# Node stages of a four-layer graph network: spline clip on ScalarE, ball sums in the product loop, normalisation and tables as one pipeline, output by blocks

### What is the reference?

```python
def _layernorm(x, axis=-1, eps=1e-05):
    m = jnp.mean(x, axis=axis, keepdims=True)
    v = jnp.var(x, axis=axis, keepdims=True)
    return (x - m) / jnp.sqrt(v + eps)
...
    x = _layernorm(x + _L0_gnn_ref(...))   # mean of x[src] per dst, then two 256x256 products
    x = _layernorm(x + _L1_gnn_ref(...))   # msg = (edge_attr @ We.T + b) * h[src]; agg = segment_sum(msg)
                                           # silu(agg) @ base.T + einsum('nik,oik->no', b_splines(agg), scaled_w)
    x = _layernorm(x + _L2_gnn_ref(...))   # hyperbolic ball: logmap, segment_sum, expmap, mobius_matvec, relu
    x = _layernorm(x + _L3_gnn_ref(...))   # below
    return x

    # layer 3
    core = jnp.maximum(ei @ W1 + b1, 0.0) @ W2 + b2
    gate = jax.nn.sigmoid(ei @ Wg + bg)
    agg = jax.ops.segment_sum(gate * core, dst, num_segments=x.shape[0])
    out = agg + x
    out = (out - mu) * jax.lax.rsqrt(var + EPS) * gamma + beta
```

### Which lines change?

Mean stage: `average(w + 2)` goes ahead of `take(w)`. Spline stage: the far clip becomes a ScalarE Relu of 2 - d, GpSimd's cube goes to VectorE, and VectorE's order is cubes, next clip, combine, take. Ball stage: the bias scalars are computed first; the sums with the bias and the squared norms (formerly ScalarE) become VectorE reductions three blocks behind in the product loop; arrival, normalisation, transposes, products and stores run as one pipeline over blocks; GpSimd copies x into `k.agg`, which was set to zero before. Gate edge stage: GpSimd adds beta to `k.xs` behind its gathers. Last stage: four groups of five blocks, ScalarE normalises, each block is stored by itself. `layernorm`, `project` and `finish` go away.

```diff
@@ nodes_mean, vector @@
                 for w in range(W + 3):
+                    if w + 2 < W:
+                        average(w + 2)
                     if w < W:
                         take(w)
                     if 3 <= w:
                         table_row(w - 3)
-                    if w + 2 < W:
-                        average(w + 2)
@@ nodes_spline @@
-                def cube_far(w):
-                    pool.wait_ge(far_sq, w + 1)
-                    nc.gpsimd.tensor_tensor(sq[:, w % 2, :, :], sq[:, w % 2, :, :], far[:, w % 2, :, :], ALU.mult).then_inc(far_cubed, 1)
...
+                def reach(w):
+                    act.wait_ge(dist_in, w + 1)
+                    wait(act, far_cubed, w - 1)
+                    F(far[:, w % 2, :, :], dist[:, w % 2, :, :], ACT.Relu, bias=two[:, 0:1], scale=-1.0).then_inc(far_in, 1)
...
                 for w in range(W):
-                    if w + 1 < W:
-                        distances(w + 1)
+                    distances(w)
+                    silu(w)
+                    reach(w)
                     squares(w)
-                    silu(w)
...
-                    V.tensor_scalar(far[:, w % 2, :, :], near[:, w % 2, :, :], 2.0, 2.0, ALU.min, ALU.subtract).then_inc(far_in, 1)
...
+                def cubes(w):
                     dve.wait_ge(near_sq, w + 1)
                     V.scalar_tensor_tensor(sqn[:, w % 2, :, :], sqn[:, w % 2, :, :], 4.0, near[:, w % 2, :, :], ALU.mult, ALU.mult).then_inc(near_cubed, 1)
+                    dve.wait_ge(far_sq, w + 1)
+                    V.tensor_tensor(sq[:, w % 2, :, :], sq[:, w % 2, :, :], far[:, w % 2, :, :], ALU.mult).then_inc(far_cubed, 1)
...
-                for w in range(W + 2):
+                for w in range(W + 1):
+                    if w < W:
+                        cubes(w)
                     if w + 1 < W:
                         clip(w + 1)
-                    if 1 <= w <= W:
-                        combine(w - 1)
-                    if 2 <= w:
-                        take(w - 2)
                     if w < W:
-                        cube_near(w)
+                        combine(w)
+                    if 1 <= w:
+                        take(w - 1)
@@ nodes_ball, vector @@
+                def sums(w):
                     dve.wait_ge(mx_in, w + 1)
...
+                    V.tensor_tensor_reduce(out=njunk[:, w % 2, :], in0=mx[:, w, :], in1=mx[:, w, :], scale=1.0, scalar=0.0,
+                                           op0=ALU.mult, op1=ALU.add, accum_out=S["mxn2"][:, w:w + 1]).then_inc(mxn2_in, 1)
+
+                for w in range(W + 3):
+                    if w < W:
+                        moved(w)
+                    if 3 <= w:
+                        sums(w - 3)
...
-                link(V.memset(k.agg[:, :, :], 0.0))
+                    V.bn_stats(k.stats[:, w, :], k.xs[:, w, 0:D]).then_inc(stats_in, 1)
+                    dve.wait_ge(stats_in, w + 1)
+                    V.bn_aggr(mv[:, w, :], k.stats[:, w, :]).then_inc(var_in, 1)
+
+                def scale(w):
+                    dve.wait_ge(lroot_in, w + 1)
+                    V.reciprocal(rstd[:, w:w + 1], rstd[:, w:w + 1]).then_inc(rec_in, 1)
+                    dve.wait_ge(rec_in, w + 1)
+                    V.scalar_tensor_tensor(shift[:, w:w + 1], mv[:, w, 0:1], -1.0, rstd[:, w:w + 1], ALU.mult, ALU.mult).then_inc(shift_in, 1)
+
+                def table_row(w):
+                    dve.wait_ge(lmult, w + 1)
+                    wait(dve, stored[w % 4], w // 4 * 16)
+                    V.tensor_tensor(made[:, w % 4, :], lprod[w % 2][:, :], k.b13[:, :], ALU.add).then_inc(made_in, 1)
+
+                for w in range(W + 4):
+                    if w < W:
+                        arrive(w)
+                    if 4 <= w:
+                        table_row(w - 4)
+                    if w < W:
+                        scale(w)
@@ nodes_ball, scalar @@
-                        square_sum(w - 1, prod[(w - 1) % 2][:, 0:D], "mxn2").then_inc(mx_in, 1)
...
+                for w in range(W + 2):
+                    if w < W:
+                        act.wait_ge(var_in, w + 1)
+                        function(rstd[:, w:w + 1], mv[:, w, 1:2], ACT.Sqrt, bias=eps[:, 0:1]).then_inc(lroot_in, 1)
+                    if 1 <= w <= W:
+                        act.wait_ge(shift_in, w)
+                        function(k.xs[:, w - 1, 0:D], k.xs[:, w - 1, 0:D], ACT.Identity, bias=shift[:, w - 1:w], scale=rstd[:, w - 1:w]).then_inc(normed, 1)
+                    if 2 <= w:
+                        act.wait_ge(lturned, w - 1)
+                        wait(act, lmult, w - 3)
+                        function(lnT[:, (w - 2) % 2, :, :], lturn[(w - 2) % 2][:, 0:DC, :], ACT.Copy).then_inc(lcopied, 1)
@@ edges_gate, gpsimd @@
+                for w in range(W):
+                    nc.gpsimd.tensor_tensor(k.xs[:, w, 0:D], k.xs[:, w, 0:D], k.beta[:, :], ALU.add)
@@ nodes_gate, vector: layer(g), for each group of Q = 5 blocks @@
+                    link(V.reciprocal(rstd[0][:, part(g)], rstd[0][:, part(g)]))
+                    for w in range(g * Q, (g + 1) * Q):
+                        link.count(V.scalar_tensor_tensor(k.agg[:, w, 0:D], k.agg[:, w, 0:D], mv[0][:, w, 0:1], k.gamma[:, :], ALU.subtract, ALU.mult))
+                    for n, w in enumerate(range(g * Q, (g + 1) * Q)):
+                        link.wait(Q - 1)
+                        link.count(V.scalar_tensor_tensor(k.agg[:, w, 0:D], k.agg[:, w, 0:D], rstd[0][:, w:w + 1], k.xs[:, w, 0:D], ALU.mult, ALU.add))
...
+                stats(0, 0, var_in)
+                for g in range(NQ):
+                    if g + 1 < NQ:
+                        stats(g + 1, 0, var_in)
+                    layer(g)
+                    stats(g, 1, var2_in)
+                    if g:
+                        last_scale(g - 1)
+                last_scale(NQ - 1)
@@ nodes_gate, sync @@
                 for w in range(W):
+                    rows = min(P, N - w * P)
+                    sp.wait_ge(normed, w + 1)
+                    sp.dma_start(k.out[w * P:w * P + rows, :], k.agg[0:rows, w, 0:D]).then_inc(out_stored, 16)
```

More of the change, by code:

```diff
@@ L620, in _ @@
                     sp.wait_ge(stored[b], W // 4 * 16)
[L623 to L652, removed]
@@ L655, in project @@
[L655 to L715, removed]
@@ L851, in nodes_spline @@
         junk = tmp("n1_junk", [P, 2, D])
+        two = tmp("n1_two", [P, 1])
+        dist = tmp("n1_dist", [P, 2, NB, D])
         near = tmp("n1_near", [P, 2, NB, D])
@@ L880, in distances @@
                     act.wait_ge(turned, w + 1)
-                    wait(act, near_cubed, w - 1)
+                    wait(act, near_in, w - 1)
+                    wait(act, far_in, w - 1)
                     for n in range(NB):
-                        last = F(near[:, w % 2, n, :], turn[w % 4][:, 0:D], ACT.Abs, bias=centre[:, n:n + 1], scale=2.0)
+                        last = F(dist[:, w % 2, n, :], turn[w % 4][:, 0:D], ACT.Abs, bias=centre[:, n:n + 1], scale=2.0)
                     last.then_inc(dist_in, 1)
[L886 to L891, removed]
                 def silu(w):
@@ L914, in _ @@
                 V = nc.vector
+                V.memset(two[:, :], 2.0)
                 link(V.memset(eps[:, :], LN_EPS))
@@ L937, in combine @@
                     wait(dve, multiplied, w - 1)
-                    V.tensor_tensor(basis[:, w % 2, :, :], sqn[:, w % 2, :, :], sq[:, w % 2, :, :], ALU.subtract).then_inc(basis_in, 1)
+                    V.tensor_tensor(basis[:, w % 2, :, :], sqn[:, w % 2, :, :], sq[:, w % 2, :, :], ALU.add).then_inc(basis_in, 1)
                 def take(w):
@@ L1320, in nodes_ball @@
         part = tmp("n2_part", [P, 2, D])
+        bjunk = tmp("n2_bjunk", [P, D])
+        mjunk = tmp("n2_mjunk", [P, 2, D])
+        njunk = tmp("n2_njunk", [P, 2, D])
+        eps = tmp("n2_eps", [P, 1])
+        mv = tmp("n2_mv", [P, W, 2])
+        rstd = tmp("n2_rstd", [P, W])
+        shift = tmp("n2_shift", [P, W])
+        lnT = tmp("n2_lnT", [P, 2, DC, P])
+        made = tmp("n2_made", [P, 4, 2 * D])
+        lturn = [ctx.enter_context(nc.psum_tensor(f"n2_lturn{b}", [P, 4, P], FP32)) for b in range(2)]
+        lprod = [ctx.enter_context(nc.psum_tensor(f"n2_lprod{b}", [P, 2 * D], FP32)) for b in range(2)]
+        (mb_in, mxn2_in, stats_in, var_in, lroot_in, rec_in, shift_in, normed, lturned, lcopied, lmult, made_in) = (
+            sem("n2_" + n) for n in ("mb_in", "mxn2_in", "stats_in", "var_in", "lroot_in", "rec_in", "shift_in", "normed", "lturned", "lcopied",
+                                     "lmult", "made_in"))
+        stored = [sem(f"n2_stored{b}") for b in range(4)]
         S = {n: tmp("n2_" + n, [P, W]) for n in (
@@ L1324, in nodes_ball @@
         bs = {n: tmp("n2_b" + n, [P, 1]) for n in ("n2", "n", "t", "y2")}
-        turn = [ctx.enter_context(nc.psum_tensor(f"n2_turn{b}", [P, D], FP32)) for b in range(2)]
```

(191 more changed lines are left out.)

32 lines of the change are left out of this document (14 added, 18 removed).

### What does the profiler show before the change?

One profiled execution on the slowest core, in us unless ns is written; L12 is line 12 of the kernel. 1 busy time (PEld: TensorE's weight loads), 2 busy tenths in 40 slices (PEclk: granted clock), 3 DMA queues, 4 the chain that ended last, 5 costly groups with the idle time before them and its releaser, 6 DMA issues. The chain is left out here.

```text
span 4590.3 us, 99719 instructions
## 1 busy us (share of the span) xinstructions
PE 3851.5 (84%) x19982; PEld 3233.1 (70%) x19983; DVE 3076.5 (67%) x10002; ACT 1584.7 (35%) x4816; POOL 2686.4 (59%) x2791
## 2 busy tenths in 40 slices
PE   5999999889999999565777777753899999999993
PEld 4777777667777777454566666631799999999992
DVE  4444444446655655776777777765688888888887
ACT  0000000020000000443455555563455555555551
POOL 5777777637777777333777777710444444444441
PEclk7999999999999999787899999986999999999996
DMA  6888888637777777001434443300566666666662
GB/s 200 237 235 234 236 235 236 183 97 232 232 229 231 233 229 232 16 0 42 107 106 106 106 107 106 106 18 32 160 171 171 172 171 172 171 171 171 172 171 61
DMA packets 457139, 722.55 MB, mean 157 GB/s; under 512 B 76309, under 2 KB 347549, under 8 KB 456997
## 3 DMA queue, kind: packets, MB, share of 16 engines
q0 software_dynamic: 149696, 437.90, 35.5%
q1 hardware_dynamic: 259493, 239.79, 17.2%
q10 hardware_dynamic: 47808, 43.54, 2.7%
HBM read 664.35 MB, written 56.57 MB: 157 GB/s over the span
## 5 line engine op out<-in xcount | busy, mean ns | idle before, releaser
L357 POOL DMA_INDIRECT l_rows<-p_table,l_idx x664 | 630.3, 949 | 650.4 <-ACT l_idx L348 546.1
L348 ACT ACTIVATE l_idx<-src_t 128x2 int32 (+1 forms) x1341 | 264.3, 198 | 1527.9 <-DVE l_msg L798 774.8
L357 POOL DMA_INDIRECT l_rows<-x_table,l_idx x672 | 637.5, 949 | 249.2 <-issue 175.2
L357 POOL DMA_INDIRECT l_rows<-h_table,l_idx x664 | 645.3, 972 | 216.6 <-issue 171.3
L357 POOL DMA_INDIRECT l_rows<-in_x,l_idx x664 | 630.3, 949 | 219.5 <-issue 187.7
L364 DVE TENSOR_SCALAR l_hot<-iota,rel_t 128x128 f32<-128x128 f32 (+1 forms) x2672 | 675.6, 302 | 58.0 <-issue 50.7
L372 DVE TENSOR_TENSOR agg<-agg,l_seg 128x257 f32 (+1 forms) x1332 | 554.1, 416 | 181.8 <-issue 133.6
L1726 PE MATMUL l_p_core<-w,l_hidT 128*128 128x256 f32 x2656 | 627.0, 379 | 0.0
L1295 PE MATMUL l_seg<-l_scaled,l_hot 128*128 128x257 f32 x1344 | 390.7, 416 | 203.9 <-DVE agg L372 154.4
L1726 PEld LDWEIGHTS l_p_core<-w,l_hidT 128*128 128x128 f32 x2656 | 503.5, 190 | 66.5
L459 PE MATMUL l_prod<-we,l_attr 128*128 128x256 f32 x1992 | 485.8, 380 | 4.9 <-DMA l_attr<-in_ea 4.9
(11 more groups left out here) (325 smaller groups left out, 7861.3 us busy)
## 6 DMA issues: line engine op xcount, KB each, us to landing
l_attr<-in_ea SPq DMA_DIRECT2D x664, 192.0 KB
l_attr<-in_ea SPq DMA_DIRECT2D x666, 64.0 KB
e_table<-l_made ACTq DMA_DIRECT2D x332, 128.0 KB
l_made<-e_table SPq DMA_DIRECT2D x332, 128.0 KB
l_rows<-x_table,l_idx POOLq DMA_INDIRECT x672, 2.8
l_rows<-in_x,l_idx POOLq DMA_INDIRECT x664
l_rows<-h_table,l_idx POOLq DMA_INDIRECT x664
l_rows<-p_table,l_idx POOLq DMA_INDIRECT x664
```

The costliest lines, as they stand in the source:

```text
L348: nc.scalar.activation(idx[:, j, :], table_cols(k.src_t, u), ACT.Copy).then_inc(idx_set, 1)
L357: nc.gpsimd.indirect_dma_start(rows[:, j, e, :], None, table, bass.IndirectOffsetOnAxis(idx[:, j, e:e + 1], 0)).then_inc(gathered[j], 16)
```

### What were the times without the change?

| | value |
|---|---|
| time, median of 3 | 4591.09 us |
| profiled execution: time, span | 4592.09 us, 4590.3 us |
| busy: PE, DVE, ACT, POOL | 3851.5, 3076.5, 1584.7, 2686.4 us |
| mean node stage | about 905 to 1000 us of the span; TensorE idle 0.77 us a block before the transposes of `n_mean` |
| spline stage | about 1846 to 2130 us; TensorE's granted clock 0.84 of full |
| its two clips (L926, L928), GpSimd cube (L868) | 1.09 us each, 4.41 us |
| its take (L942, L944, L946) | start to the next instruction 1.01 to 1.07 us |
| ball stage, product loop | ends at 3087.3 us; then 4.2 us until the bias sums can start (table loads of 1.28 us), 7 us of sums (L1420) |
| ball stage, arrival to the last table row | 3136.8 to 3226.5 us; in `project` one block each 2.68 us |
| last stage with `finish` | 4517.2 to 4590.3 us; output DMA issued at 4579.74 |

### What was predicted before the run?

Edge stages keep their instructions, so gains were summed over five places where node work changes, the spline block bounded by engine sums: 95 + 14 + 14 + 31 + 25 - 3 = 176 us gone, likeliest 4415 us, range 4388 to 4450.

### Faster or slower?

Faster: a run takes 3.9% less time than it did.

The changed kernel takes 4412.26 us (median of 4 runs, 4407.12 to 4421.9) against 4591.08 us: ratio 0.9614, 95% interval 0.9596 to 0.9631. That is 179 us less; 176 were forecast.

A forecast was written before the change was run, and what follows sets the result against it.

The forecast's parts named there:

- two rows, equal shapes with 5.79 and 1.99 us: Spline stage: the combine takes 5.79 us, a same-shape cube 1.99, read as slowed by GpSimd's 4.41 us cube beside it.
- the six terms: Whole kernel: spline 95, mean 14, ball 14, ball pipeline 31, last stage 25, less 3 for beta adds; 176 us gone.
- Spline stage, 95 us gone at 8.9 us a block: Spline stage: a block falls from 13.63 to 8.9 us, 20 x 4.7 = 95 us gone.
- Ball table pipeline, "2.8 us a block": Ball arrival, normalisation and tables: 89.7 us in series become one pipeline at 2.8 us a block, 59 us; 31 gone.
- Ball product loop, bias scalars and sums, 14 us gone: Ball stage: one ScalarE reduction less per block; 4.2 us loads, 7 us sums leave path; loads return at start; 14 gone.
- Mean stage, "0.77 us a block": Mean stage: TensorE's 0.77 us wait per block for the average goes, since the average comes first; 14 us gone.
- Last stage, 25 us gone: Last stage: beta, residual add and last normalisation leave VectorE, only last blocks' output stays behind; 73 to 48 us.
- GpSimd's beta adds, 3 us back: Edge loop: GpSimd's beta adds beside it may slow VectorE, giving 3 us back.
- The strongest way to slower: New handshakes run in series: spline block 15.4 us (+35), ball pipeline 5 us a block (+10); 4636 us; slower 0.015.

### Why was the prediction right, and which steps missed?

The forecast was 4415 us, 176 less; measured were 4412.26 us, 179 less. **The main cause is that VectorE no longer waits for GpSimd in the spline stage.** In the old kernel GpSimd cubed one 128x1792 tile per block (4.41 us) while VectorE combined two others. The combine took 5.79 us, and takes 2.02 in the changed kernel. With that cube alone moved to VectorE, in the otherwise old kernel, the time fell by 72 of the 179 us. With an unrelated GpSimd multiplication of a scratch tile put beside the new loop, a VectorE operation of 2.02 us took 5.00 and the kernel 44 us more. The forecast read the same from two rows, equal shapes with 5.79 and 1.99 us, and that reading is now shown.

The Trainium skill, page SBUF — State Buffer, section Who interferes with whom, says that a VectorE instruction with two SBUF inputs contends with a GpSimd instruction that reads SBUF, and that whichever comes second is blocked until the first has finished. The trace agrees: in the old kernel the combine began at 2006.24 us, 0.50 us after GpSimd's cube, and ended at 2012.03, 1.88 us after the cube's end at 2010.15, and alone it takes 2.02.

```profile
2005.74 4.41 POOL L868 TENSOR_TENSOR n_sq<-n_sq,n_far 128x1792 f32<-128x1792 f32 x1 [8.98 <-ACT n_sq L889]
```

That the total came within 3 us is partly luck, since five of the six terms were off by 5 to 12 us and the errors cancelled. The spline stage and the table pipeline were tested by kernels of their own; the accounts of the mean stage, the ball product loop and the last stage are read from stage lengths and waits alone.

- *Spline stage, 95 us gone at 8.9 us a block*: 83 us. The old block took 13.07 us on average over the loop; 13.63 was the steady block, multiplied by 20 though the first and last blocks differ. The new one took 9.05 us, close to 8.9, but for another reason, and that is luck: the forecast took the largest of three engines' sums, TensorE's 9.3 us "less at full clock", and what holds the block is a ring. ScalarE cannot write a silu row before the product of two blocks earlier has freed the buffer, and TensorE cannot multiply before the basis that comes behind that row. From silu row to the end of its product the chain is 17.2 us long at full clock, so two buffers allow a block each 8.62 us. In the later blocks every second product took 7.70 to 8.00 us instead of 6.31 (in one of them the granted clock was 0.51 for the first 3 us), and a block took 9.39. With a third silu buffer the block fell to 7.80 us, ScalarE's own work, and the kernel took 22 us less, 4395.82 us.
- *Ball table pipeline, "2.8 us a block"*, 31 us gone: the size was wrong, 42.7 us. A block takes 1.94 us. The 2.8 came from the old 2.68 us, taken for TensorE's pace because it was busy in 46.74 of the 89.7 us. But 0.71 us of each old block was TensorE waiting for ScalarE's copy of the rows it had just transposed. With TensorE transposing a block ahead in the old kernel, the block fell to 1.96 us and the stage by 14.0 us. The other 28.7 us of the 42.7 were not tested alone. Nearly all of them lie ahead of the first table row, which came 37.8 us after the first arrival before and 9.7 after: arrival, the zeroing of `k.agg` (4.34 us on VectorE) and the normalisation of all blocks stood in line there. In the new loop VectorE and TensorE are equally full: with half of the product left out, the rows still came 1.93 to 1.94 us apart.
- *Ball product loop, bias scalars and sums, 14 us gone*: 4.9 us. The loop was to get shorter with one ScalarE reduction less per block; it did not. The old one ran 29.8 us (3057.5 to 3087.3). In the new one VectorE has two more reductions a block and ScalarE one less, and it runs 31.7 us (2954.9 to 2986.6), 1.9 more. From its start to the next per-block loop it is 48.0 us before and 38.9 after, 9.1 less, so 11.0 us of loads and sums behind it are gone. The same scalars at the stage's start cost 4.2 us (24.2 before, 28.4 after).
- *Mean stage, "0.77 us a block"*, 14 us gone: 18.9. The weight load of the same transposes waited 1.00 us for the average, and the steady block fell from 4.23 to 3.25 us. The mechanism was right; the smaller of two rows was taken.
- *Last stage, 25 us gone*: 30.7. VectorE's work fell from 57.87 to 33.89 us, and the output was no longer stored in one piece behind everything: the first store is issued at 4382.4 of 4405.3 us.
- *GpSimd's beta adds, 3 us back*: nothing. They stretch single VectorE operations near the end of the edge stage (a subtraction of 0.69 us takes up to 1.10), but that stage took 1290.7 us before and 1290.8 after.

The strongest way to slower, handshakes run in series with a spline block at 15.4 us and a table block at 5, did not come about: they took 9.05 and 1.94. The silu ring is the mild form of it.

### What carries over to other kernels?

When an operation takes much longer than another of its shape on the same engine, look at what the neighbour engine does in those microseconds before reordering anything; moving GpSimd's share of an elementwise chain to a VectorE that was already the busiest engine of the stage paid 72 us here. Before a pace is carried over into a pipeline, take out the waits inside it, which the busy share of a stretch does not show: 2.68 us a block was 1.94 of work. Where two engines wait for each other in turn, divide the length of the chain between them by the number of its buffers: 17.2 us over two were the 8.6 us a block. And count a loop by its first and last block, not by a steady block times the number of blocks.

### What did the runs show of the hardware?

- A VectorE `tensor_tensor` on 128x1792 fp32 from SBUF that began behind a GpSimd one was held until that ended: it finished 1.88 us after GpSimd, both beside the old cube and beside the scratch multiplication, and takes 2.02 alone. It went the other way too: GpSimd's scratch multiplication took 4.49 us when VectorE's `scalar_tensor_tensor` had 1.45 us left to run at its start, and 3.42 us when it had 0.39 left.
- The new order put such a meeting into the mean stage. VectorE's normalisation of a block, a `tensor_scalar` on 128x256, took 0.41 us before (8.3 us for 20) and 0.86 to 0.96 in 13 of 20 blocks after (15.5 us for 20): in the block below it begins 0.16 us behind GpSimd's addition and ends 0.40 us after it. The stage gained 18.9 us even so. Timeline of the changed kernel:

```profile
934.58 0.63 POOL L592 TENSOR_TENSOR xs<-xs,br 128x256 f32<-128x256 f32 x1 [2.36 <-PE n_turn L552]
...
934.74 0.87 DVE L526 TENSOR_SCALAR xs<-xs,n_mv,n_rstd 128x256 f32<-128x256 f32 x1
```

- In the new ball pipeline it was GpSimd that gave way: the copy below began 0.11 us behind a VectorE operation that reads two tiles, and such copies took 0.63 to 0.64 us instead of 0.40, and VectorE's operations beside it kept their lengths (0.69 and 0.47 us in the old kernel, without it). One block:

```profile
3040.60 0.68 DVE L1419 TENSOR_TENSOR n_made<-n_lprod,b 128x512 f32<-128x512 f32 x1
...
3041.46 0.48 DVE L1404 SCALAR_TENSOR_TENSOR xs<-agg,n_e,xs 128x256 f32<-128x256 f32 x1
...
3041.57 0.63 POOL L1465 COPY agg<-xs 128x256 f32<-128x256 f32 x1 [1.30 <-ACT xs L1535]
```

- In the spline loop of the changed kernel a TensorE wait of 2.72 us (before 1932.56) was followed by 3 us at a granted clock of 0.51, but another of 2.72 us (before 1861.89) by a product of 6.31 us at a clock of 1.00. Of three waits of 2.06 us, one was followed by a product of 8.00 us and two by products of 6.31. So the length of the wait alone did not decide it here, and what did stays open.

```profile
1861.89 6.31 PE L894 MATMUL n_prod<-wsp,n_basis 128*128 128x256 f32 x28 [2.72 <-DVE n_basis L846]
...
1913.62 8.00 PE L894 MATMUL n_prod<-wsp,n_basis 128*128 128x256 f32 x28 [2.06 <-DVE n_basis L846]
```
